# Retention's start reordered: two sequences prepared side by side, their roots ahead of four gathers

### What does this kernel compute?

```python
x = x + 0.5 * ffn(layernorm(x))        # shared expert + top 2 of 8 experts
x = x + retention(layernorm(x))
x = x + 0.5 * ffn(layernorm(x))

def retention(x):                      # 16 heads, q and k of 8, v of 16 channels
    q, k = split(x @ W_qk + b_qk);  v = x @ W_v + b_v
    scores = einsum('bhtd,bhsd->bhts', q, k) * mask       # causal, with decay per head
    scores = scores / clip(abs(scores).sum(-1), 1.0, 50000.0)
    ret = einsum('bhts,bhsv->bthv', scores, v)
    ret = ret * rsqrt(mean(ret * ret) + EPS)
    return ((x @ W_g + b_g) * ret) @ W_o + b_o
```

### What does the change do?

Sequence 1 gets a PSUM view of its own for the turned x and for q and k (bank 6, which retention otherwise uses from the end of sequence 0 on); its v and gates stay in bank 7. The preparations of sequences 0 and 1 are interleaved on TensorE, ScalarE and VectorE. GpSimd takes the roots of sequences 0 and 1 first, then adds a bias, issues two of the four gathers, takes the root of sequence 2, adds a bias and issues the other two.

```diff
--- before.py
+++ after.py
@@ -1236,6 +1236,7 @@
     r_ps, a_ps, t_ps = pb(4), pb(5), pb(6)
     s_t_ps = a_ps[:, SEQ:2 * SEQ]
     p_ps = pb(7).rearrange("p (k t) -> p k t", k=2)
+    second_ps = t_ps.rearrange("p (k t) -> p k t", k=2)
 
     loaded = sem("loaded")
     split_hi, split_lo, preset = sem("split_hi"), sem("split_lo"), sem("preset")
@@ -1267,6 +1268,10 @@
 
         return b < seqs - n
 
+    def turned_bank(b):
+
+        return second_ps if b == 1 else p_ps
+
     def sync_load(sp):
         for dst, src in ((w_qk[:], m["w_qk_dram"]), (w_vg, m["w_vg_dram"]), (bqk[:], m["b_qk_dram"]),
                          (decay[:].rearrange("p k t -> p (k t)"), m["decay_dram"]),
@@ -1296,22 +1301,21 @@
         def turn(b):
 
             pe.wait_ge(xn_done, TB * (b + 1))
-            if isinstance(b, int) and b == 1:
-                pe.wait_ge(g_done, 1)
-            elif not first(b):
+            if after(b, 1):
                 pe.wait_ge(g_done, b - 1)
             for j in range(TB):
-                last = pe.transpose(p_ps[:, 0, j * P:(j + 1) * P], xn[:, j, :], ident)
+                last = pe.transpose(turned_bank(b)[:, 0, j * P:(j + 1) * P], xn[:, j, :], ident)
             last.then_inc(xn_turned, 1)
 
         def project_qk(b, par):
 
             pe.wait_ge(x_lo_done, b + 1)
+            into = turned_bank(b)
             for k in range(2):
                 cols = slice(k * P, (k + 1) * P)
-                pe.matmul(p_ps[:, k, :], wqk_hi[:, cols], x_hi[par][:], start=True, stop=False)
-                pe.matmul(p_ps[:, k, :], wqk_hi[:, cols], x_lo[par][:], start=False, stop=False)
-                last = pe.matmul(p_ps[:, k, :], wqk_lo[:, cols], x_hi[par][:], start=False, stop=True)
+                pe.matmul(into[:, k, :], wqk_hi[:, cols], x_hi[par][:], start=True, stop=False)
+                pe.matmul(into[:, k, :], wqk_hi[:, cols], x_lo[par][:], start=False, stop=False)
+                last = pe.matmul(into[:, k, :], wqk_lo[:, cols], x_hi[par][:], start=False, stop=True)
             last.then_inc(qk_projected, 1)
 
         def project_rows(par, cols, done):
@@ -1475,10 +1479,10 @@
         pe.wait_ge(split_lo, 2)
         turn(0)
         project_qk(0, 0)
+        turn(1)
         project_v(0, 0)
+        project_qk(1, 1)
         project_g(0, 0)
-        turn(1)
-        project_qk(1, 1)
         scores(0, 0, 0)
         for b in range(seqs):
             sequence(b, b % 2)
@@ -1503,7 +1507,7 @@
     def scalar(act):
         def take_x(b, par):
             act.wait_ge(xn_turned, b + 1)
-            act.activation(x_hi[par][:], p_ps[:, 0, :], ACT.Copy).then_inc(x_hi_done, 1)
+            act.activation(x_hi[par][:], turned_bank(b)[:, 0, :], ACT.Copy).then_inc(x_hi_done, 1)
 
         def round_qk(b):
             act.wait_ge(f_done, b + 1)
@@ -1585,6 +1589,7 @@
         act.wait_ge(m["y_stored"], jobs_over)
         for b in range(2):
             take_x(b, b)
+        for b in range(2):
             round_qk(b)
         for b in range(seqs):
             sequence(b, b % 2)
@@ -1635,7 +1640,7 @@
 
         def split_x(b, par):
             dve.wait_ge(x_hi_done, b + 1)
-            dve.tensor_tensor(x_lo[par][:], p_ps[:, 0, :], x_hi[par][:].bitcast(F32), ALU.subtract).then_inc(x_lo_done, 1)
+            dve.tensor_tensor(x_lo[par][:], turned_bank(b)[:, 0, :], x_hi[par][:].bitcast(F32), ALU.subtract).then_inc(x_lo_done, 1)
 
         def fold_decay(b):
 
@@ -1643,7 +1648,7 @@
             if not first(b):
                 dve.wait_ge(lo_done, b)
             for k in range(2):
-                last = dve.scalar_tensor_tensor(f[:, k, :], p_ps[:, k, :], bqk[:, k:k + 1], decay[:, k, :], ALU.add, ALU.mult)
+                last = dve.scalar_tensor_tensor(f[:, k, :], turned_bank(b)[:, k, :], bqk[:, k:k + 1], decay[:, k, :], ALU.add, ALU.mult)
             last.then_inc(f_done, 1)
 
         def split_qk(b):
@@ -1748,15 +1753,15 @@
         dve.wait_ge(m["y_stored"], jobs_over)
         prep_stats(0)
         prep_normalise(0)
+        prep_stats(1)
         split_x(0, 0)
+        prep_normalise(1)
         fold_decay(0)
+        split_x(1, 1)
         split_qk(0)
         take_v(0, 0)
+        fold_decay(1)
         take_g(0, 0)
-        prep_stats(1)
-        prep_normalise(1)
-        split_x(1, 1)
-        fold_decay(1)
         split_qk(1)
         prep_stats(2)
         for b in range(seqs):
@@ -1818,11 +1823,13 @@
         pool.wait_ge(preset, 3)
         pool.wait_ge(m["y_stored"], jobs_over)
         prep_rstd(0)
+        prep_rstd(1)
         pool.wait_ge(loaded, 128)
         add_bias(0)
-        prep_rstd(1)
+        meanwhile(-1, 0)
+        prep_rstd(2)
         add_bias(1)
-        prep_rstd(2)
+        meanwhile(-1, 1)
         for b in range(seqs):
             sequence(b, b % 2)
         refine_root(seqs - 2)
@@ -1960,6 +1967,10 @@
         @block.gpsimd
         def _(pool):
             def in_retention(b, place):
+                if b < 0:
+                    for k in gathers(0, 1)[2 * place:2 * place + 2]:
+                        ffn["pool_gather"](pool, k)
+                    return
                 if place == 2:
                     ffn["late_scale"](pool, b)
                 for k in gathers(0, 1)[4 * (b + 1) + place:4 * (b + 1) + (4 if place == 2 else place + 1)]:
@@ -1970,8 +1981,6 @@
             ffn["pool_scatter"](pool, 0)
             ffn["pool_scatter"](pool, 1)
             for k in gathers(0, 0):
-                ffn["pool_gather"](pool, k)
-            for k in gathers(0, 1)[:4]:
                 ffn["pool_gather"](pool, k)
             ret["gpsimd"](pool, in_retention)
             ffn["late_rest"](pool)
```

### What does the profiler show before the change?

One profiled execution on the slowest core, in us unless ns is written; L12 is line 12 of the kernel. 1 busy time (PEld: TensorE's weight loads), 2 busy tenths in 40 slices (PEclk: granted clock), 3 DMA queues, 4 the chain that ended last, 5 costly groups with the idle time before them and its releaser, 6 DMA issues.

```text
span 1425.1 us, 31337 instructions
## 1 busy us (share of the span) xinstructions
PE 1290.1 (91%) x10776; PEld 1021.5 (72%) x10776; DVE 1103.0 (77%) x2382; ACT 1014.0 (71%) x1894; POOL 786.8 (55%) x854
## 2 busy tenths in 40 slices
PE   5599889999999399999999999899799999999993
PEld 5487678878877266777777766677587888788882
DVE  7767876666878489889988898977478666788996
ACT  1386568888888177777777766687488888888661
POOL 2577218862566245555633322488724880678586
PEclk9999999999999589999999999999799999999997
DMA  9814347866766355545443433353236775677233
GB/s 282 234 47 163 113 129 209 234 189 179 216 201 175 114 165 167 166 135 160 153 148 131 146 126 123 119 182 98 68 105 183 209 229 171 195 211 216 67 79 79
DMA packets 206045, 225.06 MB, mean 158 GB/s; under 512 B 17856, under 2 KB 160576, under 8 KB 205888
## 3 DMA queue, kind: packets, MB, share of 16 engines
q1 hardware_dynamic: 147264, 168.51, 38.6%
q0 software_dynamic: 16384, 33.59, 7.9%
q10 hardware_dynamic: 42240, 20.98, 4.9%
HBM read 132.29 MB, written 90.72 MB: 156 GB/s over the span
## 4 chain that ended last, share of the span: by engine, by line
PE 34%; DVE 11%; issue 8%; ACT 6%; DMA 4%; POOL 3%; ACTq 1%; DVEq 0%; POOLq 0%; SPq 0%
PE psum L1349 5%; PE psum L1384 4%; PE psum L1369 4%; DVE ret_masked L1676 2%; DMA ring<-y_slots,slot 2%; PE psum L513 2%; PE psum L1424 2%; PE psum L532 2%; PE psum L534 2%; PE psum L533 2%; PE psum L515 2%; PE psum L514 2%; ACT ffn_h L656 2%; POOL x_slots L1125 1%; DVE ffn_h_hi L1048 1%
## 5 line engine op out<-in xcount | busy, mean ns | idle before, releaser
L1176 POOL DMA_INDIRECT ring<-y_slots,slot x176 | 194.8, 1107 | 162.4 <-DMA y_slots<-ffn_y_rows 92.0
L1050 DVE TENSOR_TENSOR ffn_h_lo<-ffn_h,ffn_h_hi 128x1024 fp32r<-128x1024 f32 x224 | 274.5, 1226 | 7.7
L656 ACT ACTIVATE ffn_h<-psum,ffn_w_up 128x512 f32<-128x512 f32 (+1 forms) x384 | 215.1, 617 | 13.1 <-PE psum L515 8.1
L1125 POOL DMA_INDIRECT x_slots<-ffn_xn_late,slot x120 | 150.1, 1250 | 133.3 <-DVE slot L946 97.3
L1040 DVE TENSOR_TENSOR ffn_x_lo<-psum,ffn_x_hi 128x512 fp32r<-128x512 f32 x112 | 77.3, 690 | 172.9 <-ACT ffn_x_hi L631 172.7
L1523 ACT ACTIVATE ret_absed<-ret_masked 128x1536 f32<-128x1536 f32 x128 | 189.9, 1484 | 1.5 <-PE psum L1384 0.4
L1517 ACT ACTIVATE ret_masked<-psum 128x256 f32<-128x256 f32 x256 | 98.6, 385 | 119.9 <-DVE ret_masked L1676 118.9
L1676 DVE TENSOR_TENSOR ret_masked<-psum,ret_mask 128x512 f32<-128x512 f32 x256 | 172.9, 675 | 9.0 <-PE psum L1349 8.9
L1125 POOL DMA_INDIRECT x_slots<-xn_early,slot x128 | 137.1, 1071 | 43.2 <-issue 35.9
L1048 DVE CAST ffn_h_hi<-ffn_h 128x1024 fp32r<-128x1024 f32 x224 | 155.7, 695 | 3.7 <-PE psum L534 3.5
L513 PE MATMUL psum<-ffn_x_hi,ffn_w_up 128*128 128x512 f32 (+1 forms) x384 | 140.3, 365 | 14.7 <-DVE ffn_x_lo L1040 11.7
(11 more groups left out here) (213 smaller groups left out, 3152.6 us busy)
## 6 DMA issues: line engine op xcount, KB each, us to landing
ffn_w_up<-up_rows SPq DMA_DIRECT2D x96, 514.0 KB, 4.3
qk_copies<-ret_parts SPq DMA_DIRECT2D x128, 256.0 KB
ret_qk<-qk_copies SPq DMA_DIRECT2D x32, 1024.0 KB
ffn_xj<-x_slots SPq DMA_DIRECT2D x80, 256.0 KB, 4.4
y_slots<-ffn_y_rows ACTq DMA_DIRECT2D x80, 256.0 KB
x_slots<-ffn_y_rows SPq DMA_DIRECT2D x42, 256.0 KB, 4.0
up_rows<-ffn_w_down SPq DMA_DIRECT2D x8, 512.0 KB, 4.4
out<-x SPq DMA_DIRECT2D x16, 256.0 KB, 2.4
```

Of the source, the lines that this page charges most:

```text
L656: last = act.activation(to[:, cols], up_ps[c % UP_RING][:, cols], ACT.Gelu_apprx_tanh, bias=added[:, c:c + 1])
L1050: dve.tensor_tensor(h_lo[s][:], buf[:], h_hi[s][:].bitcast(F32), ALU.subtract).then_inc(lo_done, 1)
L1125: pool.indirect_dma_start(m["x_slot_rows"][half], slots_of(q, k), share_rows(n) if q == 2 else xn_rows(n), None)\
L1176: pool.indirect_dma_start(row, None, m["y_slot_rows"][q % 2][0:SHARE_JOBS[q] * JOB, :], slots_of(q, at)).then_inc(landed, 16)
```

### How long did it take before?

| | |
|---|---|
| Time, median of three runs | 1429.28 us |
| Span of the profiled execution | 1425.1 us |
| PE busy | 1290.1 us (91%) |
| VectorE (DVE) busy | 1103.0 us (77%) |
| ScalarE (ACT) busy | 1014.0 us (71%) |
| GpSimd (POOL) busy | 786.8 us (55%) |
| Slices 14 and 15 of 40 (463 to 534 us), granted TensorE clock | 5 and 8 tenths |

### What was expected?

Nothing was bound by throughput where the change acts: a single chain runs from sequence 0's stats to first scores, and TensorE waits. 4.1 - 0.3 + 1.0 = 4.8 us gained; forecast 1424.7 us, range 1421.3 to 1428.2.

### What happened to the run time?

New time over old: 0.9954, so close to no change.

The change makes the kernel faster: 1420.78 us, median of six runs (1416.57 to 1424.5), against 1427.05 us of the kernel before beside it (six runs, 1423.58 to 1430.87). The ratio is 0.9954 with a 95% interval of 0.9933 to 0.9976; of 1427.05 us that is 6.6 us less, interval 3.4 to 9.6.

What follows compares the result with a forecast made beforehand.

Steps and rivals of the forecast that it cites:

- The root comes 4.1 us earlier with the gathers behind it: Start of retention, GpSimd: root taken before the four gathers ends near 470.95 instead of 475.09 us, 4.1 us off the chain.
- Interleaving delays the split of sequence 0 by 0.3 us: Chain from root to last split: the interleaved take and split of sequence 1 may push it by some 0.3 us.
- The trip through DRAM stays at 10.2 us: From the end of the last split (481.47) to the first scores (491.66): 10.2 us, not touched by the change.
- The mask sooner behind the scores, and no wait for the next root, are worth 1.0 us together: VectorE after first scores: mask follows after about 1.0 us, not 2.0, and next normalise need not wait; 1.0 us together.
- Preparing the second sequence in another bank shortens nothing ahead of the landing, and pays afterwards: Sequence 1 in another bank: hides behind the DRAM trip, so no gain before first scores land; it pays afterwards.
- The gathers come 5 to 12 us later and are still ahead of their sums: GpSimd's four gathers at the start of retention: 5 to 12 us later, still ahead of their sums in sequence 0.
- The clock may return after the same work or at the same moment: TensorE's clock, 0.50 until about 506.7 us: same work keeps the whole gain; same moment loses half, 1427 us.
- The strongest way to slower, 0.2 us for each later sequence: Pipeline of 32 sequences: other GpSimd and VectorE order costs each some 0.2 us, 6 us in all, about 1431 us.

### Why was the prediction right in direction and somewhat low in size?

**The main cause: the first root of retention no longer stands behind four gathers, which is worth 4.06 us, and VectorE has its work for sequences 1 and 2 done before the first scores, which is worth 1.75 us; 5.8 us in all.** The time fell from 1427.05 to 1420.78 us, 6.3 us between the medians, and came out 0.5 us below the forecast range of 1421.3 to 1428.2. Distances below are counted from the first statistics of retention; numbers above 460 us are places in a trace, and a lead is how much smaller such a distance is than in the kernel before. Two runs took the halves apart. With only the four gathers moved behind the first root, the first mask of retention came 4.06 us earlier (20.47 for 24.53 us), and the kernel took 3.1 us less (interval 0.7 to 5.6). With only the two sequences prepared side by side and the gathers left in front, the mask came 0.83 us behind the scores and not 1.96, and the second mask 1.12 us behind the first and not 1.75; at the eviction of sequence 0's sums this kernel was 2.00 us ahead, though its time (ratio 0.9993, interval 0.9973 to 1.0013) does not resolve it. With both, the lead at those sums was 6.95 us in one trace and 5.32 in another, the mean 6.1; without what the trip through DRAM and the clock gave or took in each, both leave 5.8. So the split into 4.06 and 1.75 us rests on traces at the start of retention. The times alone do not show it: they give 3.1 and 1.0 us for the halves and, beside the same runs of the kernel before, 7.7 us (4.8 to 10.6) for both, with intervals too wide to say whether the halves add up.

Point by point:

- *The root comes 4.1 us earlier with the gathers behind it.* Right: it ended 1.93 us after the first statistics for 6.00, 4.07 us. The Trainium skill, PSUM — Partial Sum Buffer, section "Engine vs sequencer instructions", says that GpSimd's queue is strictly first in, first out; the trace agrees, the root had its input at 469.86 us and started at 474.09, when the last of the four gathers was over.
- *Interleaving delays the split of sequence 0 by 0.3 us.* This term was too large: nothing was lost. The split ended 12.38 us after the first statistics before and 8.32 after, 4.06 us apart, the root's own gain. ScalarE's take of sequence 1 was over at 474.07 us, just before the folded q and k were ready at 474.14.
- *The trip through DRAM stays at 10.2 us.* Right for the cause, as the change does nothing to it, but it varies: 10.19 us before, 9.62 in the first trace of the change and 10.17 in its second, 10.21 with the gathers moved alone, 10.00 with the preparation side by side alone.
- *The mask sooner behind the scores, and no wait for the next root, are worth 1.0 us together.* This is the step that failed. The mechanism was right, but the term was too small, 1.0 us for a measured 1.75. The mask took 1.12 us off, the gap behind the scores going from 1.96 to 0.84; and the interval to the second mask took a further 0.63 us off, since VectorE no longer stood 0.52 us for the root of sequence 2.
- *Preparing the second sequence in another bank shortens nothing ahead of the landing, and pays afterwards.* The first half is right. The second belongs to the order and not to the bank: with both sequences in one bank and the early order kept, the mask still came 0.84 us behind the scores and the kernel had a ratio of 0.9955 to the kernel before, 0.9954 with two banks. The Trainium skill, Perfetto Trace Analysis, section "Matmuls", advises to rotate independent groups of matmuls through different banks, so that the eviction of one overlaps the next. Here the chain in one bank ended in the shadow of the DMA, its last statistics starting at 482.26 us and the scores at 483.77, so there was nothing for the overlap to save ahead of the mask. What the one bank did cost was 0.7 us later on: its later root pushed two gathers back, and VectorE stood 1.39 us for a gathered block.
- *The gathers come 5 to 12 us later and are still ahead of their sums.* The first two came 5.1 and 5.2 us later, the other two 13.9 and 14.0, more than was said; VectorE did not wait for any of them when it took up the first gathered blocks, 20.50 us after the first statistics.
- *The clock may return after the same work or at the same moment.* It moved with the work: full speed was granted 13.1 us after the first mask before, and 11.3 and 13.8 us after it in two traces of the changed kernel, where that is 37.6, 30.1 and 33.1 us after the first statistics. From the seventh mask to the eviction of the sums it took 10.65 us in the one and 11.74 in the other, 11.22 before. So the clock added 0.57 us once and took 0.52 once. As the same kernel did both, it is not counted to the gain.
- *The strongest way to slower, 0.2 us for each later sequence.* A steady loss from one sequence to the next did not show: from the sums of sequence 0 to those of sequence 31 it took 483.9 us before and 483.1 and 485.4 us in two traces of the change. But leads were lost there in steps, as the table below shows.

With the terms as measured the forecast sum of 4.8 us becomes 5.8: 0.3 us that was not lost, and 0.75 us that was gained on top. The time that was forecast, 1424.7 us, was 3.9 us too high, for two reasons. The forecast gain of 4.6 us (1429.28 less 1424.7; the sum gives 4.8) was 1.7 us below the difference of the medians, though inside the interval of 3.4 to 9.6. The other 2.2 us lie in the base: 1429.28 us was a median of three runs, and beside the change the same kernel had 1427.05 us in six. Later sets gave 1425.91 us in 24 and 1427.0 in 13. From 1427.05 the measured 5.8 us lead to 1421.2, and 1420.78 was measured; from 1425.91 they lead to 1420.1, and 1418.87 was measured when the changed kernel was run again.

What stays open is how much of a lead at the start of retention reaches its end. In one execution of each kernel:

| Kernel | Lead at the sums of sequence 0 | From these to the sums of sequence 31 | of it at half clock | Lead at the sums of sequence 31 |
|---|---|---|---|---|
| Before | 0 | 483.9 us | 3.4 us | 0 |
| Changed, first trace | 6.95 us | 483.1 us | 3.4 us | 7.70 us |
| Changed, second trace | 5.32 us | 485.4 us | 6.8 us | 3.81 us |
| Gathers moved alone | 4.47 us | 483.4 us | 3.4 us | 4.96 us |
| Side by side alone | 2.00 us | 486.6 us | 13.6 us | -0.67 us |
| Side by side, one bank | 5.55 us | 487.0 us | 10.2 us | 2.42 us |

Half clock is added up from the granted clock in windows of 5 us. The three longest stretches are the three with more than 3.4 us of it. One such window, in which TensorE was busy throughout, is of the kernel prepared side by side with the gathers in front (stretch, its length, busy us of each engine, granted clock, DMA share, GB/s):

```profile
...
622.00:627.00 5.00, 5.00 (x72) 2.89 (x70) 3.59 (x12) 2.64 (x4) 4.06 (x5) 0.66 0.65 226
...
```

All three executions are of kernels that prepare side by side, but so is the first trace of the change, which had only the 3.4 us. Whether the falls are chance or come with the new order, six executions do not show. The times of the changed kernel, 6.6 and 7.7 us less in two sets, show no large loss by it.

### What carries over to other kernels?

At a border where a pipeline starts anew, look at what a small step on the chain stands behind in its engine's queue. Here 1.0 us of arithmetic stood behind four gathers whose blocks nothing used for another 20 us. While the chain is away in a long transfer, let the other engines finish whatever stands ahead of the first consumer; count each wait that this removes by itself, and try the order alone before spending a second buffer on it. A median of three runs is no firm base for a forecast of a few microseconds where single runs spread over ten.

### What did the runs show that was not expected?

In the kernel that prepares both sequences side by side but leaves the four gathers in front of the first root, the clock rose just as the preparation ended on TensorE and fell again before the scores. Its windows:

```profile
...
475.00:480.00 5.00, 3.98 (x17) 3.58 (x18) 3.59 (x8) 1.01 (x2) 1.30 (x2) 0.50 0.00 0
480.00:485.00 5.00, 2.31 (x11) 2.02 (x10) 2.61 (x6) 0.63 (x1) 0.00 (x0) 0.78 0.61 214
485.00:490.00 5.00, 0.57 (x8) 0.52 (x8) 0.83 (x6) 0.00 (x0) 2.62 (x4) 0.56 0.65 220
490.00:495.00 5.00, 2.77 (x18) 1.69 (x14) 4.43 (x11) 2.79 (x5) 0.72 (x1) 0.50 0.71 218
...
```

Half speed is 1.2 GHz of the 2.4. Full speed was granted from about 482.2 to 485.6 us. TensorE had been busy for 3.98 us of the window from 475 to 480 and on to 482.30 us, when the gates of sequence 0 were projected; from then to 489.43 us it waited for the DMA. The short stretch of full speed therefore bought next to nothing, and the clock was at 0.50 again when the scores began.

The other surprise is the spread. In the six runs of the change a lower mean granted clock mostly goes with a longer time: 1416.57 us at 0.974, 1420.32 at 0.969, 1424.5 at 0.966. That is 8 us for one kernel, more than the change is worth.
